# A two-layer graph kernel: the test of the edge list moved between the layers, the choice of path moved to the end, and the start reordered

### Which function is being tuned?

```python
h = jnp.maximum(_layernorm(x, axis=-1), 0.0)
# layer 0 (row = src, col = dst)
out   = h @ W_self.T + b_self
neigh = h[col] @ W_neigh.T + b_neigh
agg   = segment_sum(neigh, row)
count = clip(segment_sum(1, row), 1)
x = x + out + agg / count
# layer 1
h = jnp.maximum(_layernorm(x, axis=-1), 0.0)
deg = segment_sum(1, dst)
norm = deg ** -0.5 [src] * deg ** -0.5 [dst]
x = x + relu(segment_sum(h[src] * norm, dst))
```

### What was edited?

- The quick layer 1 stands in no branch. After both layers each engine waits for the flag, and only a flag that says "not right" enters the general path.
- The digits, the comparisons, the products and the sums of the test leave the start and layer 0. The edge list is loaded at step 93 of layer 0, the digits and comparisons are made after layer 0's last step, the products and totals are formed on TensorE ahead of layer 1's first step, and VectorE reads the products and judges in layer 1's first steps (-2, -1 and 2). ScalarE copies the totals at layer 1's step 0.
- All ten slots of `X` are loaded at once at the start; the scratch tiles of the test lie elsewhere.
- The drawing of group 1 is moved about: eight draws, at steps -3 to 1, one fewer of them ahead of the first block's statistics; the splitting of the bias goes to step -3, two memsets go to steps 4 and 5.

```diff
+    EDGES_AT = LAG[0] + NB - RING[0] + 2
-    def either(eng, fast, general):
+    def unless_right(eng, general):
         eng.wait_ge(s_flag, 1)
         with eng.If(eng.value_load(flag[0:1, 0:1], min_val=0, max_val=1)):
-            fast()
+            eng.wait_ge(s_flag, 1)
         with eng.Else():
             general()
...
 # SyncE
-            sp.dma_start(es[:, :], src...)     # and ed, en
-            for s in range(EARLY):
+            for s in range(RING[0]):
                 load(0, 0, s)
...
-            sp.wait_ge(s_found, 2)
-            sp.wait_ge(s_facts, 2)
-            sp.wait_ge(s_digits, 2 * len(CUTS))
-            for s in range(EARLY, RING[0]):
-                load(0, 0, s)
+            def step0(turn, off):
+                step(0, turn, off)
+                if off == EDGES_AT:
+                    sp.dma_start(es[:, :], src...)   # and ed, en
...
 # ScalarE
-            digit(0)
-            digit(1)
             take_lot(0)
-            for n in range(2, 2 * len(CUTS)):
-                digit(n)
...
             def step1(turn, off):
+                if first(turn, 1) and off == 0:
                     act.wait_ge(s_total, 1)
                     nc.scalar.copy(verdict...).then_inc(s_total_read, 1)
...
             schedule(0, act, step0)
+            for n in range(2 * len(CUTS)):
+                digit(n)
+            schedule(1, act, step1)
...
 # TensorE, between the layers
+            pe.wait_ge(s_facts, 2)
+            pe.wait_ge(s_digits, 2 * len(CUTS))
+            pe.wait_ge(s_coded, 2 * TB)
+            for m, (left, right) in enumerate(pairs_of):
+                for c in range(0, PADDED, P):
+                    last = nc.tensor.matmul(product(m), ...)
+            last.then_inc(s_prod, 1)
+            pe.wait_ge(s_sums, 1)
+            nc.tensor.matmul(totals, ...).then_inc(s_total, 1)
+            pe.wait_ge(s_total_read, 1)
+            for q in range(QUADS):
+                last = nc.tensor.matmul(p_T[:, q, :], ones3[:, :], bias3[:, :], start=True, stop=True)
+            last.then_inc(s_open, 1)
+            schedule(1, pe, step1)
...
 # VectorE, group 1 beside the first blocks
                 if k == -4:
                     marks(1)
+                    code_links(1)
                 if k == -3:
-                    code_links(1)
                     draw(1, 0)
-                if -2 <= k <= 0:
-                    draw(1, 2 * k + 5)
-                    draw(1, 2 * k + 6)
+                    split_bias()
+                if k == -2:
+                    draw(1, 1)
+                if -1 <= k <= 1:
+                    draw(1, 2 * k + 4)
+                    draw(1, 2 * k + 5)
...
+            def check(k):
+                if k == -2:
+                    read_products()
+                if k == -1:
+                    add_products()
+                    count_full()
+                    cut_sums()
+                if k == 2:
+                    read_totals()
+                    judge()
...
             schedule(0, dve, step0)
+            V.memset(of_edges[:, :, EC:PADDED], 0.0).then_inc(s_facts, 1)
+            for n in range(2 * len(CUTS)):
+                cut_digit(n)
+                if 1 <= n < 4:
+                    compare_edges(n - 1)
+            schedule(1, dve, step1)
```

More of the change, by code:

```diff
@@ L41 @@
 RING = (10, 8)
-EARLY = 6
 HR = (2, 4)
@@ L103, in gnn @@
     RUNS_AT, DIS_AT = 74, 81
-    COUNT_AT, SUM_AT = 89, 91
+    EDGES_AT = LAG[0] + NB - RING[0] + 2
     COUNTS, SCRATCH, TOTALS = 2 * P, 2 * P + BT, 2 * P + BT + PARTS * GROUP_BLOCKS
@@ L238, in gnn @@
         ptr_i = sb("ptr_i", [TP, TB], i32)
-        win = sb("win", [TP, TB, 2 * WIN], i32)
+        wins = sb("wins", [P, max(TB * 2 * WIN, 2 * EC)], i32)
+        win = wins[0:TP, 0:TB * 2 * WIN].rearrange("p (b w) -> p b w", b=TB)
+        part = wins[0:ER, 0:2 * EC].rearrange("p (k c) -> p k c", k=2)
         mark = sb("mark", [TP, 3, LOOKED])
@@ L264, in gnn @@
         X = sb("X", [P, max(RING), SLOT])
[L265 to L269, removed]
+        assert RING[1] + 2 <= max(RING) and EC <= 2 * SLOT
+        en = X[0:ER, RING[1]:RING[1] + 2, :].rearrange("p s c -> p (s c)")[:, 0:EC].bitcast(i32)
+        starts, passed, hot = (work[:, NT * k:NT * (k + 1)] for k in range(3))
         IDX = sb("IDX", [P, max(RING), DRAWS], i32)
@@ L284, in gnn @@
         sizes = (HR[0] * BT * XW, HT * 2 * GT * P, 2 * 2 * (GT * P + 2 * BT))
-        area = sb("area", [P, max(sum(sizes), 9 * (EC + P) // 2)])
+        OUTS = HR[1] * BT * D
+        area = sb("area", [P, max(sum(sizes), OUTS + 9 * (EC + P) // 2)])
         cuts = [sum(sizes[:k]) for k in range(4)]
@@ L290, in gnn @@
         PADDED = -(-EC // P) * P
-        of_edges = area[:, 0:9 * PADDED // 2].bitcast(bf16).rearrange("p (k c) -> p k c", k=9)
+        of_edges = area[:, OUTS:OUTS + 9 * PADDED // 2].bitcast(bf16).rearrange("p (k c) -> p k c", k=9)
         digits = of_edges[:, 0:6, :].rearrange("p (e k) c -> p e k c", e=2)
@@ L359, in product @@
         def product(m):
-            return p_O[2 + m // 4][:, P * (m % 4):P * (m % 4) + P]
+            return p_T[:, m // 4, P * (m % 4):P * (m % 4) + P]
         s_samples = sem("samples_loaded")
@@ L441, in _ @@
             sp.dma_start(brow[0:1, 1, :], b_neigh.rearrange("(a n) -> a n", a=1)).then_inc(s_w, 16)
-            sp.dma_start(es[:, :], src.rearrange("(r c) -> r c", c=EC)).then_inc(s_edges, 16)
-            sp.dma_start(ed[:, :], dst[0:E].rearrange("(r c) -> r c", c=EC)).then_inc(s_edges, 16)
-            sp.dma_start(en[:, :], dst[1:E + 1].rearrange("(r c) -> r c", c=EC)).then_inc(s_edges, 16)
             def load(l, turn, off):
@@ L480, in _ @@
                              ).then_inc(s_bias, 16)
-            sp.wait_ge(s_found, 2)
-            sp.wait_ge(s_facts, 2)
-            sp.wait_ge(s_digits, 2 * len(CUTS))
-            for s in range(EARLY, RING[0]):
-                load(0, 0, s)
-            schedule(0, sp, lambda turn, off: step(0, turn, off))
+            def step0(turn, off):
+                step(0, turn, off)
+                if off == EDGES_AT:
+                    sp.dma_start(es[:, :], src.rearrange("(r c) -> r c", c=EC)).then_inc(s_edges, 16)
+                    sp.dma_start(ed[:, :], dst[0:E].rearrange("(r c) -> r c", c=EC)).then_inc(s_edges, 16)
+                    sp.dma_start(en[:, :], dst[1:E + 1].rearrange("(r c) -> r c", c=EC)).then_inc(s_edges, 16)
+            schedule(0, sp, step0)
             for s in range(HR[0]):
                 sp.wait_ge(stored[0][s], 16 * len(range(s, NB, HR[0])))
[L491 to L496, removed]
+            for s in range(RING[1]):
+                load(1, 0, s)
+            schedule(1, sp, lambda turn, off: step(1, turn, off))
+            for s in range(HR[1]):
+                sp.wait_ge(stored[1][s], 16 * len(range(s, NB, HR[1])))
             def general():
@@ L521, in general @@
                     sp.wait_ge(gs["put"][r], 16 * NG)
-            either(sp, fast, general)
+            unless_right(sp, general)
         @block.gpsimd
@@ L579, in may_gather @@
                         pool.wait_ge(row_ready, own_rows(i - RING[0]))
[L580 to L583, removed]
                         pool.sem_inc(idx_seen[0], 1)
@@ L642, in _ @@
             schedule(0, pool, lambda turn, off: step(0, turn, off))
[L644 to L648, removed]
+            for s in range(HR[0]):
+                pool.wait_ge(stored[0][s], 16 * len(range(s, NB, HR[0])))
+            stage(1, 0, 0)
+            schedule(1, pool, lambda turn, off: step(1, turn, off))
             def general():
@@ L681, in general @@
                     pool.wait_ge(gs["put"][r], 16 * EC)
-            either(pool, fast, general)
+            unless_right(pool, general)
         @block.scalar
@@ L794, in step0 @@
                     take_lot(lot_at(off))
-                if off == SUM_AT:
-                    act.wait_ge(s_total, 1)
-                    nc.scalar.copy(verdict[0:1, 0:2, :], totals.rearrange("p (a b) -> p b a", b=2)).then_inc(s_total_read, 1)
                 if there(0, turn, off + 1):
@@ L801, in step1 @@
             def step1(turn, off):
+                if first(turn, 1) and off == 0:
+                    act.wait_ge(s_total, 1)
+                    nc.scalar.copy(verdict[0:1, 0:2, :], totals.rearrange("p (a b) -> p b a", b=2)).then_inc(s_total_read, 1)
                 if there(1, turn, off + 1):
@@ L809, in _ @@
             schedule(0, act, step0)
-            def fast():
-                schedule(1, act, step1)
+            for n in range(2 * len(CUTS)):
+                digit(n)
+            schedule(1, act, step1)
             def general():
@@ L825, in general @@
                         root_of(c)
-            either(act, fast, general)
+            unless_right(act, general)
         @block.tensor
@@ L852, in _ @@
             turn_lot(0)
-            pe.wait_ge(s_facts, 2)
-            pe.wait_ge(s_digits, 2 * len(CUTS))
```

(62 more changed lines are left out.)

### Where does the old version spend its time?

The page is one execution under the profiler, slowest core; times in us unless marked ns, Lnnn a source line. Parts: engine busy times, 40 slices in busy tenths (PEclk is TensorE's granted clock), DMA queues, the critical chain, the costliest instruction groups (busy, mean ns, idle before and its releaser), DMA issues.

```text
span 1273.9 us, 31688 instructions
## 1 busy us (share of the span) xinstructions
PE 859.9 (68%) x10292; PEld 775.3 (61%) x10292; DVE 1028.8 (81%) x2873; ACT 1041.3 (82%) x2679; POOL 756.6 (59%) x934
## 2 busy tenths in 40 slices
PE   1268999999999999999999813333333343333334
PEld 1267998999899999988999713333333333333334
DVE  7569999999999999998988446777777786777776
ACT  2278999999999999998999456777888887888886
POOL 3705666666666666665553076666666676666660
PEclk9679999999999999999999955655556555556555
DMA  5304666666666766665553256888778877778874
GB/s 193 116 20 154 198 200 199 200 191 198 189 194 194 214 187 201 197 196 183 180 172 140 113 177 206 240 239 238 237 241 237 236 239 245 237 233 236 242 238 177
DMA packets 76795, 252.44 MB, mean 198 GB/s; under 512 B 16114, under 2 KB 16484, under 8 KB 76676
## 3 DMA queue, kind: packets, MB, share of 16 engines
q1 hardware_dynamic: 57412, 210.46, 51.1%
q0 software_dynamic: 19264, 40.48, 13.7%
HBM read 146.50 MB, written 104.37 MB: 197 GB/s over the span
## 4 chain that ended last, share of the span: by engine, by line
PE 53%; another core or an unknown queue 17%; DVE 11%; ACT 11%; issue 6%; DMA 1%; POOL 0%; DVEq 0%; SPq 0%; ACTq 0%; POOLq 0%
PE p_O L920 14%; PE p_O L932 12%; PE p_T L894 7%; PE p_T L875 6%; PE p_O L974 4%; DVE ST L1335 4%; PE p_T L974 4%; ACT p_O L745 3%; ACT p_T L745 3%; PE p_O L928 3%; ACT work L745 3%; DVE area L1426 2%; PE p_T L904 1%; PE p_T L838 1%
## 5 line engine op out<-in xcount | busy, mean ns | idle before, releaser
L745 ACT ACTIVATE work<-X,shift,scale 128x128 f32<-128x128 f32 x1231 | 504.2, 487 | 1.8 <-DVE shift L1381 1.3
L1335 DVE BATCH_NORM_STATS2 ST<-X 128x6 f32<-128x256 f32 x1080 | 374.6, 416 | 14.8 <-DMA X<-x_table 7.0
L637 POOL DMA_INDIRECT X<-in_x,IDX x294 | 291.0, 990 | 103.3 <-issue 71.8
L637 POOL DMA_INDIRECT X<-x_table,IDX x294 | 283.9, 966 | 82.7 <-issue 80.4
L974 PE MATMUL p_O<-work 32*128 32x128 f32 x1600 | 153.3, 430 | 182.2 <-remote 145.7
L974 PE MATMUL p_T<-work 32*128 32x128 f32 x1536 | 147.0, 429 | 156.6 <-remote 142.6
L974 PEld LDWEIGHTS p_O<-work 32*128 32x128 f32 x1600 | 133.6, 319 | 195.6 <-issue 166.4
L974 PEld LDWEIGHTS p_T<-work 32*128 32x128 f32 x1536 | 128.2, 319 | 168.8 <-issue 161.9
L920 PE MATMUL p_O<-wnT,area 128*128 128x128 f32 x1568 | 220.7, 283 | 7.4 <-DVE area L1406 4.7
L932 PEld LDWEIGHTS p_O<-wsT,area 128*128 128x128 f32 x1568 | 207.7, 193 | 7.4
L932 PE MATMUL p_O<-wsT,area 128*128 128x128 f32 x1568 | 208.4, 277 | 0.0
(11 more groups left out here) (158 smaller groups left out, 1006.3 us busy)
## 6 DMA issues: line engine op xcount, KB each, us to landing
x_table<-area SPq DMA_DIRECT2D x98, 528.0 KB
X<-x_table SPq DMA_DIRECT2D x98, 528.0 KB
X<-in_x SPq DMA_DIRECT2D x98, 512.0 KB
out_x<-area SPq DMA_DIRECT2D x98, 512.0 KB
X<-in_x,IDX POOLq DMA_INDIRECT x294
X<-x_table,IDX POOLq DMA_INDIRECT x294
es<-in_src SPq DMA_DIRECT2D x1, 488.5 KB, 3.5
ed<-in_dst SPq DMA_DIRECT2D x1, 488.5 KB, 4.3
```

The source lines that it names most:

```text
L637: nc.gpsimd.indirect_dma_start(got(s)[:, k, 0:w], None, table, bass.IndirectOffsetOnAxis(ap=IDX[:, s, k:k + 1], axis=0)).then_inc(gathered ...
L745: last = nc.scalar.activation(o, row(l, s, r), ACT.Relu, bias=shift[:, s, r:r + 1], scale=scale[:, s, r:r + 1])
L1335: last = V.bn_stats(ST[:, s, r:r + 2, :].rearrange("p r k -> p (r k)"), of)
```

### How fast was the old version?

| | |
|---|---|
| median of 3 runs | 1278.44 us (1275.6 to 1278.69) |
| profiled execution | 1275.65 us, span in the trace 1273.9 us |
| busy over the span | TensorE 859.9 us (68%), VectorE 1028.8 (81%), ScalarE 1041.3 (82%), GpSimd 756.6 (59%) |
| VectorE busy, 30 to 60 us | 19.95 of 30 us |
| TensorE busy, 640 to 700 us | 59.95 of 60 us |
| TensorE busy, 720 to 780 us | 17.23 of 60 us |
| granted TensorE clock | 0.792 over the span, 0.99 from 90 to 640 us, 0.56 from 780 to 1240 us |

### What happened to the run time?

The edit hardly moved the run time (+0.29%).

| | before | after |
|---|---|---|
| median | 1275.07 us | 1278.83 us |
| ratio to before, 95% interval | | 1.0029 (1.0023 to 1.0036) |
| profiled execution, span | 1275.65, 1273.9 us | 1278.42, 1276.6 us |
| granted TensorE clock, 90 to 640 / 780 to 1240 us | 0.99 / 0.56 | 1.00 / 0.55 |

The changed kernel is slower by 0.29%, 3.8 us; the prediction had it 2 to 3 us faster. (The kernel before was run again beside the changed one, hence its other median.) Each profiled execution lies within 0.6 us of its kernel's median. The instructions and their busy times are nearly the same (VectorE 1028.9 us busy, ScalarE 1041.6, TensorE 860.3), so the loss is one of idle time, and the two traces place it.

The account below looks back on a forecast made before the run. VectorE was taken to bound the start until its first block statistics at 43.46 us, GpSimd's gather burst what follows. Start -3.5 us, seam +1.5, branch about even: -2 to -3 us, so 1275.5 us, range 1267 to 1283.

Parts of the forecast that it names:

- the start: Until layer 0's first block statistics: 6 to 7 us less VectorE work, of which 2 to 3 counted, plus 1: -3.5 us.
- the seam between the layers: Between layers 0 and 1: the test holds back ScalarE and TensorE 6 us, mostly hidden in VectorE's 14.17 us stall: +1.5 us.
- moving the branch: Taking the branch out from between the layers gives back 1 us and costs about that at the end.
- The other side: Stalls go by code position: between layers 6 us add fully, digits 2 more, start returns nothing; about 1284 us; slower 0.18.
- code that is loaded late: At the start, ScalarE's standstill until 68.38 us with input ready, read as code coming late while GpSimd issues 30 gathers.

### Why was the prediction wrong?

The prediction was 1275.5 us, 2 to 3 us faster. It was made of three terms: the start would give 3.5 us, the seam between the layers would cost 1.5 us because a stall hides the rest, and moving the branch would come out even. The kernel became 0.29% slower (3.8 us): its 1278.83 us lie inside the stated range of 1267 to 1283, but it moved the other way.

**Main cause.** The test of the edge list, moved from the start to the seam, is not hidden there: it makes the seam 4.1 us longer, nearly as much as emptying the start had given (4.5 us at the first sum of layer 0, 5.3 at the last), and the branch moved to the end costs 1.5 to 1.7 us on top. With the test left out the kernel took 1276.2 us, level with the kernel before (ratio 1.0000, 0.9985 to 1.0014). With the test left out and the branch back in the seam it took 1273.4 us (0.9979, 0.9966 to 0.9992). Read as a sum: no test anywhere gives 0.21%, the branch at the end takes 0.21%, the test in the seam 0.29%; together 0.29% slower, the measured value. The three are uncertain by about 0.13, 0.20 and 0.16%, so the branch's term is only just clear of nothing; what the traces show of it is the longer stretch from the last store's issue to the end.

**The start: the course was right, the size too small.** It was said that VectorE would be 6 to 7 us earlier and that ScalarE's stall, which ends with GpSimd's burst of gathers, would eat most of it. VectorE was 7.2 us earlier at its first statistics, and the stall did end at the same time (68.27 against 68.38 us). But the first sum of layer 0 was 4.5 us earlier and its last 5.3, where 3.5 were counted: the prediction looked at the time at which the stall ends, not at what had been done ahead of it (a whole block transposed and aggregated).

**The seam: the step that failed.** It was said that the test's 6 us past TensorE's first step at 749.10 us are mostly hidden, because VectorE stands still until 771.22 us anyway, and +1.5 us was counted. The seam became 6.3 us longer, 146.3 to 152.6 us from the last sum of layer 0 to the 41st half-block sum of layer 1. The event that the prediction watched did come earlier: layer 1's first sum was at 767.03 us. But work is hidden in a stall of one engine only if the others lose nothing by it. In the kernel before, the first steps had run ahead of the stall, so four blocks were normalised and the sums behind it came quickly, ten in 22.6 us. With the test in front of these steps two blocks and most of a third were ready, and the same ten took 27.9 us. Of the 6.3 us the runs put 4.1 on the test (148.5 us without it). About 1.6 of these come before layer 1 has begun: ScalarE's first normalising is 19.7 us after the last sum of layer 0, 18.1 without the test. The other 2.2 us come without any test and with the branch on either side (148.5 and 148.2 us): VectorE's stall then ends 1.7 us after the last gather of the burst is issued, in the kernel before 0.05 us after it. Why is open.

**Which part of the test costs.** The strongest explanation by the trace was that ScalarE and TensorE wait for the totals (TensorE's first step comes 12 us later). With the matmul of the totals, their copy and the judging left out, but the products still read and summed, almost nothing came back: the seam was 150.6 us and the ratio 1.0029. VectorE's stall of 10.87 us in front of the reading stayed, and it held back the others. With the reading left out too, only digits, comparisons and products kept, four executions took 1275.9 to 1278.0 us, as without any test, and six 1281.5 to 1282.9 us (ratio of all 1.0028); the profiled one, of the six, had a seam of 152.4 us with its stalls on other engines. So the totals are not the main cost; whether the reading of the products is, was not settled.

**The branch: it does not come out even.** It was to give 1 us in the seam and cost that at the end. With the branch gone SyncE did issue the first load of layer 1 earlier, 0.07 us ahead of GpSimd's first index copy instead of 0.9 us behind it, but with no test in the way the seam is the same with the branch there or not (148.2 and 148.5 us). At the end every engine reads the flag and takes the branch with nothing left to overlap: from the last store's issue to the end 4.9 to 5.4 us in the six kernels with the branch there, 3.4 and 3.5 us in the two without.

**The other side.** The forecast's counter-case, stalls that go by place in the code with the start returning nothing, gave the right sign for a wrong reason. (Its 1284 us are 8 us above the profiled execution's 1275.65; from the median of 1278.44 that the forecast starts from, they would be 1286.) The start did return its gain, and the stalls do follow the burst. Pausing the gathers brought VectorE's stall in the seam from 10.70 to 6.06 us, and at the start ScalarE's from 19.25 to 2.62 us.

### What carries over to other kernels?

A stall is not slack. Before counting added work as hidden in one, look at what each engine had finished when it began and at how fast the pipeline ran behind it, and compare the traces at a mark well inside the steady stretch, not at the first event after the stall. Work moved out of one fill phase into another is not removed, and a branch put at the very end has nothing to overlap with. Where several engines stand still without a visible releaser while one engine issues a long run of gathers, pace the run to what is consumed: here one wait per block at the start, added to the changed kernel, was worth four times what the whole change cost (14.8 against 3.8 us). The same pause between the layers was worth about 0.1%, which is not clear of nothing, so each burst has to be tried by itself.

### What did the runs show of the hardware?

While GpSimd issues indirect gathers back to back (0.94 us each, 0.3 us apart), other engines whose inputs, by the trace, have been made can stand still for 7 to 19 us, and go on 0 to 4 us after the issue of the burst's last gather: ScalarE at 68.27 us (burst to 64.7 us) and, in the kernel before, at 68.38 us (to 66.0 us), VectorE at 751.21 us (to 748.4 us) and, in the kernel before, at 771.22 us (to 771.2 us). ScalarE can also get one instruction through in the middle of a burst, as at 60.68 us in the kernel before. The data movers are not busy then; here is the stretch of the start in the kernel before, by busy us of each engine, then granted clock, DMA share and GB/s:

```profile
50.00:66.00 16.00, 1.65 (x8) 1.24 (x6) 3.27 (x8) 1.30 (x3) 12.23 (x13) 0.50 0.22 55
```

The DMA share is 0.22. That pausing the gathers shortens the stalls is shown (19.25 to 2.62 us, 10.70 to 6.06 us). What the engines wait for is not. The prediction took it for code that is loaded late. The list of transfers of the changed kernel, 47 to 68 us, has no packet of the instruction queues at all; with the gathers paced, 47 to 60 us, there is one. First the changed kernel, then the paced one (queue, kind: packets, MB, share of 16 engines):

```profile
q0 software_dynamic: 480, 0.98, 17.6%
```

```profile
q0 software_dynamic: 161, 0.33, 9.4%
q8 instruction: 1, 0.02, 0.5%
```

But these packets do not come where late code would need them. The one of the paced kernel moves between 56 and 57 us, after ScalarE has gone on at 51.81 us; in the changed kernel the first is at 72 to 73 us, after ScalarE's 68.27 us. In the kernel before two come in the middle of the burst (51 to 52 and 54 to 55 us), and between 55 and 77 us, where ScalarE's second stall ends, there is none. So the recorded code packets do not bear the reading out. A rival that no run tested is a release from another engine, or the issue of single instructions, that comes late while GpSimd issues: in the kernel with digits and products only, TensorE's matmuls of layer 1's first step came one at a time from 749 to 759 us, with up to 2.18 us between them and no wait that the profile shows.

The Trainium skill, page "Runtime: NRT & Kernel Launch", section "Instruction fetch mechanics", says that each engine's sequencer fetches the next block of its code through a DMA queue of its own while it works, and that this is "mostly hidden". Outside the bursts the traces agree: in layer 0 of the kernel before, 90 to 640 us, TensorE is busy for 539.63 of 550 us while 84 code packets come. Whether code is late in the bursts no run shows.
